# Graph kernel of four layer pairs: in-degrees counted after the first sort, attention scores spread by a product, one shared block for all stages

## The chip, the cores and the metric

One core of a Trainium2 chip runs the whole program in one launch. The metric is the device time of the program in microseconds. The kernel before takes 6226.33 us (median of three runs, 6206.16 to 6261.21).

## What is computed

The reference takes 3125 nodes of 256 features (f32) and a list of 53125 directed edges, and applies four pairs of a graph layer and a feed-forward layer.

- Layer 0: rows are scaled to unit length (`H`), a graph convolution with the degree norms `dinv[src] * dinv[dst]`, and beside it a global term `beta / n * (H @ (H.T @ H) @ W_V)`; then a mixture of four experts, whose gate is an attention of 4 heads over a second graph, of 2048 nodes and 32768 edges.
- Layer 1: a graph convolution, an attention of one head, and a mixture of dense experts.
- Layer 2: an attention of four heads with 64 channels each, a batch norm, an attention of one head, and a mixture with routing.
- Layer 3: two neighbour sums with linear layers and batch norms, and a routed mixture.

An attention scores an edge from node s to node d with leaky_relu(es[s] + ed[d]), takes the maximum over the edges that reach d, and sums exp(score - maximum) * h[s] over them, divided by the sum of these weights. `h` is the features times W; es and ed are h times two vectors.

## The kernel before, in words

Nodes lie in 25 tiles of 128. Each graph becomes a dense table of counts in HBM: cell (s, d) holds the number of edges from s to d, 3200 x 3200 in f32 for the first graph (`table1`), 2048 x 2048 for the second (`table2`). Neighbour sums are then matmuls with blocks of these tables, and an attention reads beside them a mask (`far`), which is a large number wherever there is no edge.

The front of the program, in order: the stage "start" sets constants on POOL, writes the diagonal of ones into both tables by DMA, and sorts the first edge list on DVE with a bitonic network (`sort_edges`; steps across partitions go through PE and a copy on ScalarE), so that equal edges are counted once. In the gaps of this sort the in-degrees are counted (class `InDegrees`): one-hots of the low 7 bits and of the high bits of every destination, made by DVE in bf16 (`dve_low`, `dve_high`) or by ScalarE (`act_low`), multiplied on PE in 26 slices of 16 chunks (`pe_sum`). Once cells and counts are there, POOL writes the counts into `table1` by 416 indirect DMAs (line 457, `scatter1`). While it does, the other engines compute attention weights, the layer norm `l0g_ln`, the gram matrix `l0g_gram` (lines 2515 to 2530), `dinv`, and the products `l0g_w` (line 2581) and `l0g_z` (line 2582). Then "sort2" sorts the second edge list, POOL scatters it by 256 indirect DMAs, and `aggregate_as_landed` (`l0g_agg`) reads `table1` group by group: DVE cuts the counts to exact ones (line 1134), PE sums neighbours with two halves of the features of different weight (line 1081) and turns the counts (line 1098), ScalarE makes a 0/1 mask from the turned block (line 1057), DVE multiplies it to the large number (line 1120), and ScalarE's queue stores it as the mask `far`. Each sum leaves PSUM in two additions on DVE (lines 1109 and 1114).

An attention (`gat`) has three stages before the change. `product_nm` multiplies all 25 tiles by W, extended with the columns of es and ed (line 782), and DVE stores the result (lines 1781, 1784). `score_rows` turns the es columns into rows: each score is split into three bf16 parts, turned on PE (line 1221) and spread over 128 partitions by a matmul with ones (line 1233), with copies by ScalarE and DVE. Then `attend` (one head) or `attend_heads` (four) runs. It begins with "looks": for one destination tile, DVE adds the row of es scores to the mask rows and takes the maximum (line 1717 or 1490), 3200 or 2048 elements. The class `Looks` says which are done up front and which later beside the sums. POOL makes the "tops", the shift of each destination, from the looks of the first span of four tiles (lines 1613 to 1628 or 1350 to 1366), and only then do the scores' exponents and the sums over neighbours begin.

Every stage is one program per engine. Up to the experts of layer 0 all stages stand in one block (class `Stretch`): at a stage's end, SP, PE, ScalarE and DVE add to a semaphore and wait for all four (`meet`), and POOL runs through on its own program. Behind that, each stage has its own block with its own end and a barrier of all engines (lines 114 and 116), after which its semaphores are cleared and used again.

## Time and profile before

| | |
|---|---|
| runs | 6226.33 us median (6206.16 to 6261.21) |
| profiled execution | 6226.04 us, span 6224.3 us |
| mean granted clock of TensorE | 0.847 of full speed |
| busy share of the span | PE 70%, PE weight loads 46%, DVE 53%, ScalarE 35%, POOL 20% |
| HBM | 733.36 MB by DMA, 118 GB/s over the span |

The chain of work that ended last covers only the last stage, so the profile is read stage by stage. In the rows, PE is the matmul engine and PEld its weight loads, ACT is ScalarE, POOL is GpSimd, SP the queue that issues loads; a small q behind a name is the engine's sequencer. "issue" as the releaser of an idle time means that the engine waited for nothing that the profile shows. An f32 matmul of two steps is recorded as four matmuls and four weight loads per tile (100 for 25 tiles), a transpose or a bf16 matmul as one, and a few per cent of the records are missing.

### The profile page before, as it was taken

What the parts mean: (1) busy time and instruction counts of PE and PEld (TensorE: products, weight loads), DVE (VectorE), ACT (ScalarE), POOL (GpSimd) and SP (SyncE); (2) the same over time, 40 slices, a digit from 0 to 9 for tenths busy, and PEclk for the clock granted to TensorE, in tenths of its full rate; (3) what the DMA queues carried; (4) which work ended last, traced back from release to release, by engine and by line L of the source; (5) the groups of instructions that cost most, each with busy time, mean ns of one, the idle gap of its engine ahead of it and who ended that gap; (6) DMA issues with size and microseconds to landing.
All of it is one profiled execution on the core that took longest, in us unless ns stands there. A gap on an engine that the chain in (4) does not pass through costs nothing. (4 is left out here: it accounts for less than half of the span.)

```text
span 6224.3 us, 59790 instructions
## 1 busy us (share of the span) xinstructions
PE 4387.5 (70%) x18528; PEld 2884.3 (46%) x18528; DVE 3277.3 (53%) x6398; ACT 2156.4 (35%) x4165; POOL 1223.2 (20%) x1470
## 2 busy tenths in 40 slices
PE   1222136769947849687999769899769587989557
PEld 1111124547741137575777612322357455756346
DVE  8400063461159874785111489898688535453513
ACT  5100012231138810453222258788545311021212
POOL 1566616610013100110000021111011111000042
PEclk9855567889968879897999879899889798999778
DMA  9100013531164445553000044444155333734176
GB/s 355 61 1 1 1 43 127 166 96 39 45 200 159 126 162 187 185 179 74 0 0 0 26 152 160 129 158 149 62 195 173 107 108 114 223 125 139 70 207 209
DMA packets 460071, 733.36 MB, mean 118 GB/s; under 512 B 114081, under 2 KB 258974, under 8 KB 453004
## 3 DMA queue, kind: packets, MB, share of 16 engines
q1 hardware_dynamic: 410012, 690.18, 33.6%
q0 software_dynamic: 30096, 19.30, 1.1%
q10 hardware_dynamic: 19680, 20.48, 1.0%
q8 instruction: 131, 2.15, 0.1%
q14 instruction: 152, 1.25, 0.1%
HBM read 587.26 MB, written 147.21 MB: 118 GB/s over the span
## 5 line engine op out<-in xcount | busy, mean ns | idle before, releaser
L1425 PE MATMUL l2g_a_agg_acc<-all_x,l2g_a_h 128*65 128x512 f32 (+1 forms) x1400 | 644.0, 584 | 23.9 <-ACT l2g_a_agg_flat L1450 21.1
L457 POOL DMA_INDIRECT table<-first_count,first_cell x416 | 405.8, 975 | 345.6 <-DVE first_cell L403 170.4
L1523 DVE SCALAR_TENSOR_TENSOR all_x<-all_x,l2g_a_agg_counts 128x512 f32<-128x512 f32 (+1 forms) x700 | 404.8, 626 | 116.2 <-ACT all_x L1473 115.4
L1462 ACT ACTIVATE l2g_a_agg_z<-l2g_a_agg_z 128x512 f32<-128x512 f32 (+1 forms) x700 | 344.3, 537 | 141.3 <-PE l2g_a_agg_z L1405 116.2
L1473 ACT ACTIVATE all_x<-l2g_a_agg_z 128x512 f32<-128x512 f32 (+1 forms) x700 | 353.3, 567 | 0.1
L924 PE MATMUL l3g_agg_acc<-l3g_agg_halves,l3g_agg_exact 128*128 128x512 f32 x1250 | 304.6, 398 | 53.0 <-DVE l3g_agg_exact L977 48.1
L2014 DVE SCALAR_TENSOR_TENSOR all_x<-l1f_moe_py,l1f_gate,all_x 128x256 f32 x200 | 96.7, 484 | 445.4 <-PE l1f_moe_py L1971 445.4
L457 POOL DMA_INDIRECT table<-all_count,all_cell x256 | 268.5, 1049 | 236.4 <-DVE all_cell L403 116.3
L1425 PEld LDWEIGHTS l2g_a_agg_acc<-all_x,l2g_a_h 128*65 128x65 f32 x1400 | 169.3, 144 | 286.4 <-issue 206.5
L1660 PE MATMUL l1g_gat_agg_acc<-l1g_gat_h,l1g_gat_agg_p 128*128 128x257 f32 x1250 | 281.7, 385 | 21.0 <-DVE l1g_gat_agg_p L1749 14.2
L1660 PE MATMUL l2g_b_agg_acc<-l2g_b_h,l2g_b_agg_p 128*128 128x257 f32 x1250 | 281.9, 385 | 19.6 <-DVE l2g_b_agg_p L1749 12.8
L924 PEld LDWEIGHTS l3g_agg_acc<-l3g_agg_halves,l3g_agg_exact 128*128 128x128 f32 x1250 | 237.5, 191 | 115.7 <-DVE l3g_agg_exact L977 48.7
L1998 ACT ACTIVATE l1f_moe_hid<-l1f_moe_ph,l1f_vec 128x640 f32<-128x640 f32 x160 | 141.5, 884 | 425.5 <-PE l1f_moe_ph L1985 425.5
L1660 PEld LDWEIGHTS l1g_gat_agg_acc<-l1g_gat_h,l1g_gat_agg_p 128*128 128x128 f32 x1250 | 236.2, 192 | 63.8 <-DVE l1g_gat_agg_p L1749 21.5
L1660 PEld LDWEIGHTS l2g_b_agg_acc<-l2g_b_h,l2g_b_agg_p 128*128 128x128 f32 x1250 | 236.2, 192 | 62.6 <-DVE l2g_b_agg_p L1749 20.3
L1057 ACT ACTIVATE l0g_agg_mask<-l0g_agg_pt,first_unit 128x512 bf16<-128x512 f32 (+3 forms) x175 | 106.3, 640 | 297.5 <-remote 151.3
L2094 DVE TENSOR_TENSOR l0f_moe_part<-l0f_moe_py,l0fw_b 128x256 f32<-128x256 f32 x100 | 42.5, 425 | 305.1 <-PE l0f_moe_py L2071 305.1
L1098 PE MATMUL l0g_agg_pt<-all_ident,l0g_agg_exact 128*128 128x128 f32 x625 | 113.9, 326 | 124.6 <-ACT l0g_agg_mask L1057 95.3
L977 DVE TENSOR_SCALAR l3g_agg_exact<-l3g_agg_counts 128x640 fp32r<-128x640 f32 x250 | 123.3, 493 | 147.7 <-PE l3g_agg_acc L924 142.1
L1985 PE MATMUL l1f_moe_ph<-l1f_xt,l1f_w 128*128 x640 | 189.9, 452 | 0.0
L1971 PE MATMUL l1f_moe_py<-l1f_w,l1f_moe_hid 128*128 128x256 f32 x800 | 179.7, 380 | 5.3 <-ACT l1f_moe_hid L1998 5.3
L1985 PE MATMUL l1f_moe_ph<-l1f_moe_hid,l1f_w 128*128 128x320 f32 x640 | 179.3, 433 | 5.3 <-ACT l1f_moe_hid L1998 5.3
(796 smaller groups left out, 9282.1 us busy)
## 6 DMA issues: line engine op xcount, KB each, us to landing
l3g_agg_counts<-table SPq DMA_DIRECT2D x250, 320.0 KB, 3.4
l2g_a_agg_counts<-table SPq DMA_DIRECT2D x300, 256.0 KB, 4.3
table<-counting_eye_rows SPq DMA_DIRECT2D x25, 1600.0 KB, 38.3
l0g_agg_counts<-table SPq DMA_DIRECT2D x125, 320.0 KB
l1g_agg_counts<-table SPq DMA_DIRECT2D x125, 320.0 KB, 3.4
l2g_a_agg_mask<-far SPq DMA_DIRECT2D x50, 800.0 KB, 4.3
l1g_gat_agg_counts<-table SPq DMA_DIRECT2D x150, 256.0 KB, 4.0
l2g_b_agg_counts<-table SPq DMA_DIRECT2D x150, 256.0 KB, 3.9
```

The source lines that it names most:

```text
L457: pool.indirect_dma_start(self.table, bass.IndirectOffsetOnAxis(ap=self.cell[:, b, p:p + 1], axis=0), self.count(b, p), None, bounds_check ...
L924: last = pe.matmul(acc[:, to % n_banks, :], exact[:, i % n_exact, j * P:(j + 1) * P], halves[:, k, :], start=(k == 0), stop=False, skip_gr ...
L977: dve.tensor_scalar(exact[:, i % n_exact, :], counts[:, i % n_ring, :], WHOLE, None, ALU.min).then_inc(counts_set, 1)
L1098: last = pe.transpose(pt[:, at % 2, (piece - 4 * q) * P:(piece - 4 * q + 1) * P], exact[:, (block_at[u] + kk) % n_exact, j * P:(j + 1) * P ...
L1425: pe.matmul(to, rhs(t, r * per + h), p[:, u % n_p, 0:n], start=(t == 0), stop=(t == nt - 1), skip_group_check=True).then_inc(summed, 1)
L1462: act.activation(z[:, u % nz, 0:n], z[:, u % nz, 0:n], ACT.Relu, scale=1.0 - SLOPE).then_inc(bent, 1)
L1473: act.activation(p[:, u % n_p, 0:n], z[:, u % nz, 0:n], ACT.Exp).then_inc(exp_ready, 1)
L1523: dve.scalar_tensor_tensor(out=w, in0=w, scalar=1.0, in1=counts[:, b % n_counts, 0:n], op0=ALU.min, op1=ALU.mult).then_inc(weighted, 1)
L1660: last = pe.matmul(acc[:, j, 0:width], p[:, u % n_p, j * P:(j + 1) * P], rhs(t, 0), start=(t == 0), stop=(t == nt - 1), skip_group_check=True)
L1971: last = pe.matmul(py[:, ny % 4, 0:D], hid[-1][:, e % nh[-1], k, tt * P:(tt + 1) * P], last_w[:, e, k, :], start=(k == 0), stop=(k == k_la ...
L1985: last = pe.matmul(ph[:, nb % 2, j, 0:half], w[:, e, k, m * P:(m + 1) * P], rhs, start=(k == 0), stop=(k == kk - 1))
L1998: act.activation(hid[kind][:, e % nh[kind], m, :].rearrange("p (j n) -> p j n", j=2), ph[:, nb % 2, :, 0:half], func, bias=bias[:, e, m:m ...
```

## The change

- In-degrees. The counting leaves the first sort. `InDegrees` now works in 13 slices of 32 chunks, with one-hots of the low 6 bits (128 x 2048) and of the high bits (128 x 1600), which DVE alone makes, from f32 to bf16. The parts and the first eight high one-hots stand on DVE in the gram's stage; a new stage `in_degrees` follows it with the other five high ones, 13 low ones, 416 bf16 matmuls (64 weight columns, 50 moving ones), and two f32 matmuls that join the halves.
- The first aggregate. ScalarE makes the mask with its final factor at once (positive now, so looks subtract it), and DVE's product is gone. The exact counts come from an operation of two inputs in all groups but the last. In the last group PE adds both halves of the features into the same columns, so that one addition on DVE remains.
- Attentions. `product_nm` and `score_rows` become one stage, `scores_and_looks`. The scores of the first head (or the first two) are computed as rows by a product with a weight column copied 128 times; ScalarE takes all results out of PSUM; DVE does the first looks (6, 12 or 16, `looks.ahead`) beside PE's product with W. The scores of heads 2 and 3 are spread as before, by split, turn and ones, now with bf16 turns. The masks of these looks are loaded in this stage.
- Blocks. After the experts of layer 0 a second `Stretch` is opened, in which POOL takes part in each meeting, and a real block end comes only when 104 semaphores are used up.

The core of the diff:

```diff
@@ class Stretch
+    ROOM = 104
     def semaphores(self, cx, name, names):
+        if self.used + len(names) > self.ROOM:
+            self.__exit__(None, None, None)
+            self.__enter__()
...
     def meet(self):
-        met, arrived = self.met, 4 * self.meetings
+        met, arrived = self.met, (4 if self.apart else 5) * self.meetings
...
+        if not self.apart:
+            @self.block.gpsimd
+            def _(pool):
+                pool.drain().then_inc(met, 1)
+                pool.wait_ge(met, arrived)
@@ sort_edges, on DVE
         mark(dve.tensor_reduce(o.carry[:], c.odd_signs[:], AX, ALU.add))
-        if indeg is not None:
-            dve.sem_inc(step, 1)
-            n += 1
-            indeg.dve_parts(dve, ids[1])
-            more(dve)
-            dve.tensor_copy(indeg.slim_lane[:], indeg.lane[:]).then_inc(indeg.parted, 1)
-            dve.wait_ge(indeg.parted, 9)
-            for _ in range(4):
-                indeg.dve_high(dve)
...
@@ new stage after the gram
+def in_degrees(nc, c, indeg, degree):
...
+            @block.vector
+            def _(dve):
+                for i in range(indeg.slices):
+                    if i >= indeg.EARLY:
+                        indeg.dve_high(dve, i).then_inc(high_made, 1)
+                    if i >= 2:
+                        dve.wait_ge(summed, i - 1)
+                    indeg.dve_low(dve, i).then_inc(low_made, 1)
+                dve.wait_ge(summed, indeg.slices)
...
+            @block.tensor
+            def _(pe):
+                for i in range(indeg.slices):
+                    if i >= indeg.EARLY:
+                        pe.wait_ge(high_made, i - indeg.EARLY + 1)
+                    pe.wait_ge(low_made, i + 1)
+                    for k in range(n):
+                        last = pe.matmul(sums[:, 0:2 * T], indeg.low_hot[:, i % 2, k, :], indeg.high_hot(i)[:, k, :],
+                                         start=(i == 0 and k == 0), stop=(i == indeg.slices - 1 and k == n - 1),
+                                         skip_group_check=True)
+                    last.then_inc(summed, 1)
...
@@ the gram's stage, on DVE
+                indeg.dve_parts(dve, dst, parted)
+                for i in range(indeg.EARLY):
+                    indeg.dve_high(dve, i)
                 dve.wait_ge(gram_ps, 1)
...
@@ aggregate_as_landed
                         act.activation(mask[:, u % 2, q * 512:q * 512 + n], pt[:, (quad_at[u] + q) % 2, 0:n], ACT.Relu,
-                                       bias=unit[:, 0:1], scale=-1.0).then_inc(quad_read, 1)
+                                       bias=unit[:, 0:1], scale=FAR).then_inc(quad_read, 1)
...
+                                for half in range(2):
+                                    last = pe.matmul(acc[:, j, 0:D], exact[:, i % n_exact, j * P:(j + 1) * P],
+                                                     halves[:, k, half * D:(half + 1) * D], start=(kk == 0 and half == 0),
+                                                     stop=(end and half == 1), skip_group_check=True)
...
-                        dve.tensor_scalar(exact[:, i % n_exact, :], counts[:, i % n_ring, :], WHOLE, None, ALU.min
-                                          ).then_inc(counts_set, 1)
+                        if sg + 1 < len(LANDS):
+                            dve.scalar_tensor_tensor(out=exact[:, i % n_exact, :], in0=counts[:, i % n_ring, :], scalar=WHOLE,
+                                                     in1=counts[:, i % n_ring, :], op0=ALU.min, op1=ALU.min
+                                                     ).then_inc(counts_set, 1)
...
-                    if u:
-                        make_mask(u - 1)
...
@@ scores_and_looks, in the place of product_nm and score_rows
+            @block.tensor
+            def _(pe):
+                pe.wait_ge(wide_set, per)
+                for i, (o, q) in enumerate(first):
+                    if i >= 2:
+                        pe.wait_ge(es_out, i - 1)
+                    t, n = quads[q]
+                    for k in range(KD):
+                        last = pe.matmul(es_ps[:, i % 2, 0:n * P], wide[:, o, k, :], fm[:, k, t * P:(t + n) * P],
+                                         start=(k == 0), stop=(k == KD - 1))
+                    last.then_inc(es_done, 1)
+                for t in range(T):
+                    if t >= 4:
+                        pe.wait_ge(stored, t - 3)
+                    for k in range(KD):
+                        last = pe.matmul(acc[:, t % 4, 0:width], fm[:, k, t * P:(t + 1) * P], wx[:, k, :],
+                                         start=(k == 0), stop=(k == KD - 1))
+                    last.then_inc(done, 1)
...
+            @block.scalar
...
+                for i, (o, q) in enumerate(first):
+                    spread(i, o, q)
+                for t in range(T):
+                    act.wait_ge(done, t + 1)
+                    ps = acc[:, t % 4, 0:width]
+                    if t < nt:
+                        act.activation(ec[:, :, t], ps[:, w_cols:width], ACT.Copy)
...
+            @block.vector
...
+                for o in range(per):
+                    dve.tensor_copy(wide[:, o], over_last(wx[:, :, w_cols + o], P)).then_inc(wide_set, 1)
+                for n in range(n_split):
+                    look(n)
+                if heads > 1:
+                    split_scores()
+                for n in range(n_split, looks.ahead):
+                    look(n)
```

## Rows read from the trace of the kernel before

**Rows 1.** The page's line of busy time, share of the span and instructions.
```profile
PE 4387.5 (70%) x18528; PEld 2884.3 (46%) x18528; DVE 3277.3 (53%) x6398; ACT 2156.4 (35%) x4165; POOL 1223.2 (20%) x1470
```
**Rows 2.** Windows: stretch, length, busy time, clock, DMA share (dinv, l0g_w, l0g_agg).
```profile
463.00:484.00 21.00, 1.40 (x7) 1.22 (x7) 2.81 (x20) 0.23 (x1) 14.71 (x16) 0.50 0.02 0
484.00:701.00 217.00, 43.70 (x101) 27.29 (x102) 12.08 (x25) 0.00 (x0) 149.28 (x154) 0.52 0.02 1
...
895.00:1311.00 416.00, 286.43 (x1300) 216.75 (x1300) 209.34 (x486) 114.18 (x200) 268.55 (x256) 0.84 0.46 148
```
**Rows 3.** Line 457, the indirect DMAs: count, min/median/max ns, first and last start.
```profile
L457 POOL DMA_INDIRECT table<-first_count,first_cell x416: 970/972/1337, 197.9 to 777.9; - x139
L457 POOL DMA_INDIRECT table<-all_count,all_cell x256: 967/973/2057, 895.1 to 1282.5; - x128
```
**Rows 4.** Timeline (start, length, engine, line, operation, idle before) behind the first scatter.
```profile
784.47 10.28 PE L782 MATMUL l0g_z_acc<-early_gw,early_xt 128*128 128x256 f32 x36 [0.74 <-DVE first_z L2582]
...
795.55 0.43 DVE L321 SCALAR_TENSOR_TENSOR counting_x<-counting_ends 128x256 f32<-128x256 int32 x1 [0.34 <-DVEq L101]
```
**Rows 5.** Groups by line, 484 to 701 us: count, busy us, mean ns, idle before, releasers.
```profile
L782 PE MATMUL l0g_w_acc<-early_w,early_xt 128*128 128x256 f32 x100 | 43.6, 596 | 121.0 <-issue 79.4 <-DVE first_h L2581 22.6 <-ACTq L96 19.0
```
**Rows 6.** Timeline of l0g_ln: two of ScalarE's nine copies of turned tiles.
```profile
248.22 0.60 ACT L747 ACTIVATE early_xt<-l0g_ln_pt 128x512 f32<-128x512 f32 x1 [3.70 <-remote]
...
285.13 0.60 ACT L747 ACTIVATE early_xt<-l0g_ln_pt 128x512 f32<-128x512 f32 x1 [5.05 <-remote]
```
**Rows 7.** Windows over the products h of l0f_gat, l1g_gat, l2g_a.
```profile
1787.60:1809.50 21.90, 21.50 (x100) 21.41 (x100) 6.25 (x50) 0.00 (x0) 0.00 (x0) 0.50 0.00 1
2471.50:2495.80 24.30, 23.71 (x100) 20.01 (x100) 12.28 (x50) 0.00 (x0) 0.00 (x0) 0.93 0.00 1
3522.10:3546.90 24.80, 24.18 (x100) 20.10 (x100) 12.43 (x50) 0.00 (x0) 0.00 (x0) 0.93 0.00 1
```
**Rows 8.** Timeline of l1g_gat: score rows, a look, first and last top operation.
```profile
2496.55 0.20 DVE L1183 COPY l1g_gat_rows_both<-l1g_gat_ec 128x25 f32<-128x25 f32 x1 [0.73 <-PEq L116]
...
2509.85 3.49 DVE L1717 CUSTOM_DVE_ANT_0 l1g_gat_agg_junk<-l1g_xt,l1g_gat_agg_mask 128x3200 bf16<-128x3200 f32 x1 [4.98 <-DMA l1g_gat_agg_mask<-far]
...
2524.99 3.54 POOL L1613 TENSOR_TENSOR l1g_gat_agg_top<-l1g_gat_agg_smax,l1g_gat_ec 128x4 f32<-128x4 f32 x1 [18.82 <-DVE l1g_gat_agg_smax L1717]
...
2535.09 0.21 POOL L1628 TENSOR_TENSOR l1g_gat_agg_cols<-l1g_gat_agg_rest,l1g_gat_agg_mid 128x8 f32<-128x8 f32 x1
```
**Rows 9.** Timeline: the last operation on the first tops in l0f_gat and l2g_a.
```profile
1870.14 0.21 POOL L1366 TENSOR_TENSOR l0f_gat_agg_cols<-l0f_gat_agg_top,l0f_gat_agg_mid 128x8 f32<-128x8 f32 x1
...
3626.16 0.21 POOL L1366 TENSOR_TENSOR l2g_a_agg_cols<-l2g_a_agg_top,l2g_a_agg_mid 128x8 f32<-128x8 f32 x1
```
**Rows 10.** Timeline of the start, on DVE: first part, wait for constants, first sorting step.
```profile
5.17 0.37 DVE L508 TENSOR_SCALAR counting_whole<-counting_ends 128x416 int32<-128x416 int32 x1
...
24.44 0.29 DVE L334 CAST counting_slim_lane<-counting_lane 128x256 bf16<-128x256 f32 x1 [14.45 <-POOL counting_places L2422]
...
28.41 0.47 DVE L339 TENSOR_SCALAR counting_x<-counting_x,counting_carry 128x512 f32<-128x512 f32 x1
```
**Rows 11.** Groups by line, 24 to 210 us: the in-degrees inside the first sort.
```profile
L536 DVE TENSOR_TENSOR first_h<-counting_slim_low,counting_slim_lane 128x2048 bf16<-128x2048 bf16 x13 | 29.7, 2283 | 0.0
...
L558 PE MATMUL sorting_sums<-first_z,first_h 128*128 128x25 bf16 x416 | 14.9, 184 | 66.8 <-ACT first_h L549 62.8 <-DVE first_h L536 4.0
...
L527 DVE TENSOR_TENSOR first_z<-counting_slim_high,counting_slim_lane 128x800 bf16<-128x800 bf16 x13 | 12.6, 984 | 0.0
```
**Rows 12.** Groups by line, 894 to 1311 us: the first aggregate.
```profile
L1098 PE MATMUL l0g_agg_pt<-all_ident,l0g_agg_exact 128*128 128x128 f32 x625 | 113.9, 326 | 124.6 <-ACT l0g_agg_mask L1057 95.3 <-issue 29.3
L1057 ACT ACTIVATE l0g_agg_mask<-l0g_agg_pt,first_unit 128x512 bf16<-128x512 f32 (+3 forms) x175 | 106.3, 640 | 297.5 <-remote 151.3 <-PE l0g_agg_pt L1098 93.3 <-issue 52.8
...
L1134 DVE TENSOR_SCALAR l0g_agg_exact<-l0g_agg_counts 128x640 fp32r<-128x640 f32 x125 | 53.7, 488 | 3.1 <-DMA l0g_agg_counts<-table 2.4 <-issue 0.7
L1120 DVE TENSOR_SCALAR l0g_agg_mask<-l0g_agg_mask 128x3200 bf16<-128x3200 bf16 (+2 forms) x30 | 26.1, 871 | 123.9 <-ACT l0g_agg_mask L1057 106.0 <-issue 17.8
```

More of the change, by code:

```diff
@@ L276, in _ @@
         cur = (n_local // 2 + 1) % 2
-        if indeg is not None:
-            act.wait_ge(indeg.low_ready, 1)
-            more(act)
-            for k in range(indeg.first):
-                indeg.act_low(act, k)
         for m in range(1, 8):
@@ L552, in pe_sum @@
-    def pe_sum(self, pe, eng, k, first=False, last_one=False):
-        n, i = self.SLICE, (self.of_dve if eng == "dve" else self.of_act)[k]
-        pe.wait_ge(self.hot[eng], k + 1)
-        pe.wait_ge(self.high_made, i // 2 + 1)
-        for c in range(n):
-            last = pe.matmul(self.sums[:, 0:T], self.low_hot[eng][:, k % 2, c, :], self.high_hot[:, i * n + c, :],
-                             start=(first and c == 0), stop=(last_one and c == n - 1), skip_group_check=True)
-        last.then_inc(self.used[eng], 1)
+            dve.wait_ge(parted, n)
@@ new lines, in scores_and_looks, with _ @@
+def scores_and_looks(nc, tag, c, fm, wx, w_cols, heads, nt, h, ec, tail, src_rows, ed_parts, ones, es_rows, looks, far, mask,
+                     junk, smax):
+    n_mask, n_pad, per = mask.shape[1], nt * P, looks.per
+    ch = w_cols // heads
+    width = w_cols + 2 * heads
+    quads = [(t, min(4, nt - t)) for t in range(0, nt, 4)]
+    rounds = heads // 2
+    first = [(i, q) for i in range(per) for q in range(len(quads))]
+    later = [(i, q) for i in range(per, heads) for q in range(len(quads))]
+    lanes, pitch = 4, 32
+    rows = lanes * pitch
+    n_split = min(8, looks.ahead)
+    per_round = 12
+    with Scope(nc, tag) as s:
+        wide = s.sb("wide", [P, per, KD, P])
+        if heads > 1:
+            slim_ident = s.sb("slim_ident", [P, P], BF16)
+            cols = s.sb("cols", [P, rounds, nt, lanes, pitch], BF16)
+            both = s.sb("both", [P, 3 * heads, nt])
+            high = s.sb("high", [P, 3 * heads, nt], BF16)
+            mid = s.sb("mid", [P, 3 * heads, nt], BF16)
+            rest = s.sb("rest", [P, 3 * heads, nt])
+            pt = s.ps("pt", [P, 2, 1024], BF16)
+        es_ps = s.ps("es", [P, 2, 512])
+        acc = s.ps("acc", [P, 4, 512])
+        with stage(nc, tag, *[f"mask_in{k}" for k in range(n_mask)], "wide_set", "es_done", "es_out", "done", "stored", "seen",
+                   "set", "step", "split", "turned", "copied") as (block, *sems):
+            mask_in = sems[:n_mask]
+            wide_set, es_done, es_out, done, stored, seen, set_, step, split, turned, copied = sems[n_mask:]
+            @block.sync
+            def _(sp):
+                for k in range(looks.ahead // per):
+                    if k >= n_mask:
+                        sp.wait_ge(seen, (k - n_mask + 1) * per)
+                    to = looks.all[k * per][0]
+                    sp.dma_start(mask[:, k % n_mask, :], far[to * P:(to + 1) * P, :]).then_inc(mask_in[k % n_mask], 16)
@@ L1280, in attend_heads @@
     slim = width <= 32
[L1281 removed]
+    nz, n_mask = 5, mask.shape[1]
     n_p = ring if isinstance(ring, int) else ring.shape[1]
[L1283 removed]
     nb = nt
@@ L1367, in _ @@
                     pool.sem_inc(tops_ready, 1)
-                    if beside is not None:
-                        scatter, start, end = beside
-                        scatter.run(pool, *[start + (end - start) * (sp + i) // len(spans) for i in range(2)])
             @block.tensor
@@ L1511, in finish @@
                         last.then_inc(back_read, 1)
-                for n in [*range(looks.at[1]), *looks.after.get(-1, ())]:
-                    look(n)
                 for u in range(n_batches * per):
@@ L1788, in gat @@
+        scores_and_looks(nc, tag + "_h", c, fm, c.wx[tag], w_cols, heads, nt, h, ec, tail, src_rows, ed_parts, ones, es_rows,
+                         looks, far, mask, junk, smax)
         if heads > 1:
             attend_heads(nc, tag + "_agg", c, table, far, nt, heads, ch + 1, lambda t, i: h[:, t, i, :], es_rows, ec, src_rows,
-                         ed_parts, out, eps, n_counts, lag, ring, beside)
+                         ed_parts, out, eps, n_counts, lag, ring, spans, looks, mask, junk, smax)
```

454 lines of the change are left out of this document (199 added, 255 removed).

## The prediction, made before the changed kernel ran

> **What bounds the kernel now.** I read the busy line of the page first: PE is busy for 70% of the span, DVE for 53%, POOL for 20% [rows 1]. No engine is full, so each part of the change is priced in the stage where it stands, by the wait that ends last there. The second view is a table of windows over the front of the kernel [rows 2], beside the line of the indirect DMAs [rows 3]. POOL scatters the first edge list from 197.9 to 777.9, 416 DMAs, 1.40 us each. While it does, PE is far slower than its work: 101 matmul records hold 43.7 us of work in the 217 us of l0g_w, at a granted clock of 0.52 [rows 2]. Right after it l0g_z does 36 records in 10.28 us, 0.29 each, and sort2 follows at 795.6, so the front ends 17 us behind the scatter [rows 4]. I call the slow stretch the crawl. Two prices of it: 217/101 = 2.15 us for a record (one weight load, one matmul) of an f32 product, most of whose wait is put to "issue", that is to nothing that the profile shows [rows 2, 5]; and for a transpose 1.15 us, since ScalarE starts nine copies of four transposes between 248.22 and 285.13, 36.91 us for 32 [rows 6]. The third view is the opening of each attention, in windows and timelines: from the first matmul of h to the last POOL operation on the tops, the sums over neighbours have not begun. That takes from 2471.5 to 2535.3 (63.8 us) in l1g_gat, which l2g_b repeats; from 3522.1 to 3626.4 (104.2) in l2g_a; from 1787.6 to 1870.4 (82.7) in l0f_gat [rows 7 to 9].
>
> **Part A, in-degrees leave the sort.** DVE's parts of the in-degrees begin at 5.17, then DVE waits 14.45 us for POOL's constants, and the sort's first step comes at 28.41 [rows 10]. Without them it can come near 5.3: -23 us. The 13 low one-hots of 2.28 us and nine high ones of 0.98 [rows 11] lay mostly in gaps in which DVE waited for PE's turn and ScalarE's copy; I take 8 of their 38.5 us as exposed (bounds 2 and 38). So scatter1 starts 31 us earlier, near 167, and ends near 748 at its present pace; the layernorm and the gram move with it, and the gram's end, 463 today [rows 2], comes near 432.
>
> The new stage then puts 416 bf16 pairs on PE inside the crawl. They cost PE 14.9 us of matmul time in the sort [rows 11]; no row shows such a pair in the crawl. The nearest is the transpose, a single pass, 1.15 us; the f32 record, 2.15, bounds it from above, and half a transpose, 0.5, from below. At 1.15, (748 - 432)/1.15 = 275 pairs are done when the scatter ends. The other 141 go at DVE's pace: for each 32 pairs a low one-hot of 2048 elements, 2.2 us, and a high one of 1600, 1.75 to 1.97 by twice the 800 [rows 11], so 0.125 us a pair, 18 us. The tail (copy, two matmuls, degree) takes some 4, dinv perhaps 6 of its 21 [rows 2], l0g_w and l0g_z 24 each by the 23.71 us that as many records take in l1g_gat's h [rows 7]. Sort2 starts at 748 + 18 + 4 + 6 + 48 = 824 instead of 796: **+28**. At 2.15 a pair, 147 are done and 269 remain, 34 us: +44. At 0.5 all are done at 640; dinv and 42 records of l0g_w pass under the scatter, and sort2 starts near 786: -10.
>
> DVE's one-hots now stand beside POOL's scatter, 26 operations, some 52 us. In the second scatter, with DVE busy for 209 of 416 us [rows 2], a DMA takes (1282.5 - 895.1)/256 = 1.51 us against 1.40 [rows 3]: 29 us for 209, so 52 us of DVE would cost the scatter **+7** (bounds 0 and +52). What such a hold looks like is seen at the tops: a POOL operation on four columns takes 3.54 us beside a look of 3.49, one on eight 0.21 after the looks [rows 8]. The Trainium skill ("SBUF — State Buffer", section "Who interferes with whom") says that a VectorE operation with two SBUF inputs holds off a GpSimd operation that reads SBUF, for its whole length. By it the one-hots would count in full, +52 in place of +7. The rows of the tops agree with it; the pace of the second scatter is milder.
>
> **Part B, the first aggregate.** DVE's 30 mask products (26.1 us) go, and half of the last group's additions; the exact counts of 115 blocks become an operation with two inputs, about 0.71 us at the low one-hot's rate for 640 elements, instead of 0.49 [rows 11, 12], 25 us more. DVE is busy for half of that window [rows 2], so none of it is on the path by itself. PE waits 95.3 us for ScalarE's mask pieces, while ScalarE waits 297.5 itself, half of it on "remote" [rows 12]; a shorter chain from mask to store can give some back. The last group's matmuls become 50 more of half the width, some 5 us. I take **-7**, bounds -60 and +20.
>
> **Part C, four attentions.** One head: the scores' product is 14 f32 matmuls of 512 columns, 28 records; 23.71 us for 100 records of 258 columns [rows 7] gives 0.47 each, 13 us, plus 1 to start. Six looks follow at 3.64 (3.49 and what lies between two), done at 36.5; PE's product with W needs its 23.7 after the first 13, so 37. ScalarE's two copies a tile, under 0.6 and 0.3 (512 elements take 0.60 [rows 6]), stay inside PE's 0.95. The tops of the next stage then take 13 short POOL operations and a memset, 4.2. With a meeting, 37.5 + 0.35 + 4.2 = 42 instead of 63.8: **-22**, twice. l2g_a: two heads' scores are 56 records, 26 us; eight looks end at 51.5, PE's product at 50; the split of the scores is some 30 DVE operations at 0.2 [rows 8], 6; then ScalarE copies 14 turned pieces at some 0.85 and 14 spread ones at 0.60, 20, so 77, and 5 for the tops: 82 instead of 104: **-22**. l0f_gat, whose h ran at a clock of 0.50 against 0.93 [rows 7]: 16 records of 0.94 are 15 us, h 21.5 more, the split to 43, eight looks of 2.44 to 62, tops 5.5: 68 instead of 82.7: **-15**. Sum **-81**. If the scores' product ran at the lower clock in the other three too, 13 + 26 + 13 would be lost: -29. If the looks began to overlap better than I chain them, -95.
>
> **Part D, shared blocks.** A block end shows as an idle of 0.73 us ahead of the next stage [rows 8], a meeting of the shared block as 0.34 [rows 4]. Of 67 block ends four go with the merged stages (in C), and some remain where the semaphores run out; 56 x 0.35 = **-20**. POOL joins each meeting now; if its drain makes them as dear as a block end, 0.
>
> **Sum.** The profiled execution took 6226.0 us, the median is 6226.3, so nothing is shifted. 28 + 7 - 7 - 81 - 20 = -73: **6153 us**.
>
> **Rivals.** (1) The crawl is lighter for bf16 pairs: -10 in place of +28, 6115. For it: their matmuls are the shortest; against: the transposes are as simple and take 1.15. (2) The scores' product runs at the lower clock in every attention: 6205. For it: l0f_gat's 0.50; against: 0.93 in two others. (3) The aggregate was held by its mask chain, -55 in place of -7: 6105. For it PE's 95.3 us, against it that ScalarE idles three times as long. (4) POOL is held off by the one-hots for their whole length, +52 in place of +7: 6198. For it the tops' rows, against it the second scatter. (5) Slower: the crawl does not end with the scatter's last issue. Its place is the rest of the in-degrees behind it: 141 pairs at 1.15 in place of 0.125, +144, so 6297, and l0g_w and l0g_z would add to that. It turns the sum positive once 73 us are lost, about half of those pairs. Against it: l0g_z's 36 records at 0.29 us, within 7 us of the scatter's last issue [rows 3, 4].
>
> **Chances.** Forecast 0.45, (1) 0.15, (2) 0.14, (3) 0.08, (4) 0.11, (5) 0.05, something else 0.02. A measurement of this kernel tells about 1% from no change, 62 us, so faster is below 6164. By the bounds of A and B the forecast's own case spreads by some 20 us, and three in ten of it end above 6164: faster 0.32 + 0.15 + 0.08 + 0.05 from the near ends of (2) and (4) = 0.60; slower 0.05 + 0.01 = 0.06; within 1% 0.34. The range 6085 to 6210 holds the forecast and the first four rivals and leaves out (5) and the far bounds.
>
> **What would show it.** Right: the sort's first step near 5; the scatter's first DMA near 167; the in-degrees' pairs 1.1 us apart until the scatter ends and 0.12 after; sort2 between 815 and 835; looks while PE multiplies by W, and POOL's tops at 0.2 us each; meetings of 0.35. Wrong: sort2 before 800 or after 850; a clock of 0.5 in l1g_gat's scores; POOL's DMAs over 1.45 us apart; the aggregate of layer 0 under 390 us.

## The result, and the profile after

The changed kernel took 6009.93 us in the median of ten runs (5904.34 to 6104.92); the kernel before, in ten runs on the same chip, 6224.21. By the medians that is 214 us less, 3.4%. The ratio is 0.957 (95% interval 0.951 to 0.963): faster by 4.3%, some 270 us, where 73 had been forecast, and by either measure below the forecast range of 6085 to 6210. The ratio leaves out runs more than 1.5% above the fastest; seven of the changed kernel's ten are such runs, the profiled one (span 6028.2 us) is another, and what makes them longer is shown below.

The page's busy line of the changed kernel hardly differs from [rows 1]:

```profile
PE 4398.1 (73%) x18640; PEld 2894.8 (48%) x18640; DVE 3236.9 (54%) x6106; ACT 2119.6 (35%) x4158; POOL 1188.6 (20%) x1467
```

The engines do the same work; what went is waiting, so it has to be looked for by stage. Against the span of before (6224.3) the changed kernel's is 196.1 us shorter: 85.0 up to the end of the experts of layer 0 (1703.6 before, 1618.7 after), 84 in the four attentions, each from its first operation to its last (20.5 in l0f_gat, 20.4 in l1g_gat, 24.5 in l2g_a, 18.5 in l2g_b), and the other 27 in the ends of blocks and in l1f_moe (some 7). The last two are near the forecast's 81 and 20. The first was forecast at +28 (parts A and B together).

The front in windows (columns as in [rows 2]; the busy times are those of PE, PEld, DVE, ACT and POOL, in this order, with the number of instructions behind each): the gram with DVE's first one-hots, the in-degrees, dinv with l0g_w, PE's work on l0g_z, DVE's last stores of l0g_z with sort2, the first aggregate.

```profile
250.00:297.00 47.00, 26.14 (x108) 22.01 (x108) 20.03 (x16) 2.17 (x4) 34.44 (x31) 0.77 0.02 1
297.00:335.00 38.00, 23.98 (x417) 22.57 (x417) 35.45 (x19) 0.00 (x0) 30.81 (x19) 0.52 0.02 2
335.00:373.00 38.00, 26.80 (x110) 22.79 (x110) 14.77 (x46) 0.23 (x1) 25.94 (x27) 0.81 0.02 1
373.00:462.00 89.00, 37.91 (x100) 24.69 (x100) 7.30 (x18) 0.00 (x0) 62.23 (x64) 0.58 0.02 1
462.00:698.00 236.00, 16.33 (x53) 10.73 (x53) 73.65 (x281) 5.40 (x14) 162.88 (x166) 0.50 0.02 1
711.00:1225.00 514.00, 288.63 (x1326) 221.73 (x1326) 202.72 (x402) 107.54 (x176) 308.24 (x306) 0.73 0.36 116
```

There is hardly a crawl where the one-hots are. The gram's 108 records, spread over 157 us in the kernel before (290.0 to 447.4), are done in 27 (266.9 to 293.8); the 416 pairs take 37. Behind the one-hots the crawl comes back: PE takes 89 us for the 100 records of l0g_z, DVE's stores of them go on to 516, and sort2, now beside the scatter, takes 182 us (517.4 to 698.9) instead of 99 (795.6 to 894.7). So it is not the scatter alone that decides whether the others crawl. The timeline shows who does it, and where sort2 starts (start, length, engine, line, operation, idle before):

```profile
298.29 1.90 POOL L429 DMA_INDIRECT table<-first_count,first_cell  x1 [0.30 <-issue]
299.26 8.89 DVE L489 TENSOR_TENSOR first_h<-counting_low,counting_lane 128x2048 bf16<-128x2048 f32 x4
300.50 1.90 POOL L429 DMA_INDIRECT table<-first_count,first_cell  x1 [0.30 <-issue]
...
301.60 1.90 PE L521 MATMUL indeg_sums<-first_z,first_h 128*64 128x50 bf16 x32 [0.30 <-DVE first_h L489]
...
389.00 0.42 DVE L2608 TENSOR_SCALAR first_z<-l0g_z_acc 128x256 f32<-128x256 f32 x1 [3.11 <-remote]
...
394.66 0.42 DVE L2608 TENSOR_SCALAR first_z<-l0g_z_acc 128x256 f32<-128x256 f32 x1 [5.23 <-remote]
...
517.42 0.43 DVE L311 SCALAR_TENSOR_TENSOR counting_x<-counting_ends 128x256 f32<-128x256 int32 x1 [1.20 <-issue]
```

Beside a one-hot a POOL transfer takes 1.90 us instead of the 0.97 of [rows 3], and in as long PE does 32 pairs. Some 85 us later, when POOL goes at its own pace, DVE's stores of l0g_z come 5.66 us apart, four f32 products each.

### The profile page after: what moved, and what is told of

The parts are those of the page before. It is cut to its first block and busy times, and to the rows that moved or that the text cites. A ratio compares the mean times of both kernels' runs of the same rounds, so it can differ in the third digit from the quotient of the medians.

```text
span 6028.2 us, 58871 instructions
## 1 busy us (share of the span) xinstructions
PE 4398.1 (73%) x18640; PEld 2894.8 (48%) x18640; DVE 3236.9 (54%) x6106; ACT 2119.6 (35%) x4158; POOL 1188.6 (20%) x1467
## 5 line engine op out<-in xcount | busy, mean ns | idle before, releaser
L429 POOL DMA_INDIRECT table<-first_count,first_cell x416 | 430.2, 1034 | 326.9 <-DVE first_cell L377 148.8
L243 PE MATMUL sorting_pt<-counting_turn_signs,counting_x 128*128 128x128 f32 x84 | 23.1, 448 | 263.3 <-DVE counting_x L297 146.0
L1074 PEld LDWEIGHTS l0g_agg_pt<-all_ident,l0g_agg_exact 128*128 128x128 f32 x625 | 82.8, 164 | 259.1 <-ACT l0g_agg_mask L1025 223.0
```

Source lines behind the costliest of these rows:

```text
L429: pool.indirect_dma_start(self.table, bass.IndirectOffsetOnAxis(ap=self.cell[:, b, p:p + 1], axis=0), self.count(b, p), None, bounds_check ...
L1074: last = pe.transpose(pt[:, at % 2, (piece - 4 * q) * P:(piece - 4 * q + 1) * P], exact[:, (block_at[u] + kk) % n_exact, j * P:(j + 1) * P ...
```

## The experiments

Four theories stood at the start. H: DVE's two-input one-hots hold POOL's transfers off, and while they do the other engines run. D: any busy DVE does that. R: the gain comes from the work that left the sort. S: the runs differ by the granted clock. The first four kernels ran on a chip on which the kernel before took 6104.74 us (11 runs); their ratios are to that, and are compared with each other.

**The changed kernel again.** No edit.

> The changed kernel once more, to see which stages its spread (5904 to 6105 us) lies in. Theory H (the front: while POOL issues indirect DMAs unhindered, PE, DVE and ScalarE get on slowly, and DVE operations with two SBUF inputs, which hold POOL off, let them run at full speed): the stages behind l0g_agg last the same within 3 us each, and the whole difference lies between the gram and the end of l0g_agg, where the slow stretch begins and ends at other times. Rival S (the spread is one of the clock): every PE-bound stage is longer or shorter by the same share.

Measured: 5888.42 us (two runs), ratio 0.965 (0.959 to 0.972), span 5878.9. The windows of PE's l0g_z, of DVE's last stores of it with sort2, of the first aggregate and of the experts (from PE's first matmul to its last):

```profile
360.00:400.00 40.00, 28.77 (x100) 20.34 (x100) 7.22 (x17) 0.00 (x0) 27.74 (x30) 0.83 0.02 1
400.00:566.00 166.00, 16.59 (x54) 10.76 (x53) 74.48 (x283) 6.04 (x16) 116.09 (x118) 0.51 0.02 1
577.00:953.00 376.00, 270.98 (x1325) 212.43 (x1325) 204.42 (x404) 106.66 (x176) 257.23 (x244) 0.85 0.49 158
1005.00:1467.00 462.00, 367.27 (x1440) 282.10 (x1440) 42.48 (x100) 64.63 (x81) 121.58 (x125) 0.88 0.09 28
```

and the experts in the first profile:

```profile
1273.00:1619.00 346.00, 345.20 (x1440) 273.52 (x1440) 42.45 (x100) 64.78 (x81) 0.00 (x0) 1.00 0.11 37
```

The spread of the runs lies in the front and the experts: PE's l0g_z 40 us against 89, sort2 135 (430.6 to 565.8) against 182, the aggregate 376 against 514, counted from PE's first sum. H, which expected no difference behind the aggregate, missed the experts. Here they lie beside the second scatter (807.0 to 1179.6) and take 462 us; in the first profile that scatter lay beside the aggregate, and they take 346. So of the 272 us by which the aggregate ends earlier here, 152 are left at the experts' end. From the end of the experts on (1466.7 and 1618.7) the two profiles need 4412.2 and 4409.5 us. S falls.

**The holds alone.** The kernel before with 26 two-input operations of DVE in the stage of the gram, on scrap, and nothing of the change:

```diff
+                for i in range(26):
+                    if i:
+                        dve.wait_ge(held, i)
+                    dve.tensor_tensor(flat[:, 4352:6400], flat[:, 0:2048], flat[:, 2048:4096], ALU.max).then_inc(held, 1)
```

> The kernel before with 26 DVE operations of two SBUF inputs (128x2048 f32, some 2.2 us each, results unused) added in the gram's stage, ahead of DVE's copy; nothing else changed. Theory H: POOL's DMAs come 1.6 us apart or more beside them, PE does the gram in about 30 us, DVE's copy comes at about 355 instead of 443 us, l0g_w runs fast at its beginning, sort2 starts at 500 to 680 instead of 796, and the total falls by 40 to 120 us. Rival R (the gain in the front comes from the in-degrees having left the sort, and DVE's work has no part in it): PE goes on at some 1.6 us a record, the copy stays at 443, total 6226 within 30 us.

**The same with one input.** 26 reductions of the same length in their place:

```diff
+                for i in range(26):
+                    dve.tensor_reduce(flat[:, 6000 + i:6001 + i], flat[:, 0:2048], AX, ALU.max)
```

> As the run with 26 operations of two inputs, but with 26 DVE reductions of one SBUF input (128x2048 f32 to one column). Theory H: one input does not hold POOL off, so nothing changes: DVE's copy of the gram at 443, total 6226 within 30 us. Rival D (any busy DVE lifts the slow stretch): the same gain as with two inputs, 40 to 120 us.

Measured: with the holds 6014.44 us, ratio 0.986 (0.981 to 0.991); with the reductions 6080.35, 0.993 (0.988 to 0.997), runs from 6016.68 to 6190.34. The windows from 290 to 340 us, first with the holds, then with the reductions:

```profile
290.00:340.00 50.00, 14.90 (x70) 12.77 (x68) 49.25 (x23) 0.00 (x0) 41.32 (x20) 0.69 0.01 0
```

```profile
290.00:340.00 50.00, 16.91 (x29) 7.89 (x28) 46.49 (x22) 0.00 (x0) 35.31 (x38) 0.53 0.02 0
```

and the transfers in them (count, min/median/max ns), in the same order:

```profile
L457 POOL DMA_INDIRECT table<-first_count,first_cell x20: 2020/2022/2634, 291.2 to 338.3; - x20
```

```profile
L457 POOL DMA_INDIRECT table<-first_count,first_cell x38: 970/971/973, 289.0 to 339.7; - x38
```

DVE is as busy in both. Two inputs stretch POOL's transfers to 2.02 us, one input leaves them at 0.97; PE starts 70 matmuls in the one, which end the gram's first part by 305 us, and 29 in the other. The gram's copy comes at 341.7, behind the last hold, and at 387.5 us; sort2 begins at 439 with the holds, earlier than the 500 to 680 expected, and ends at 591 and 872. So H stands: needless work on DVE made the kernel before faster by 1.4%, and R falls for the front, since nothing had left the sort here. D falls for the pace of POOL and PE, which these windows compare on one chip.

The times do not settle D by themselves. H expected the reductions to change nothing, but they are 0.7% faster than the kernel before, and three of their nine runs (6016.68 to 6028.60) are as short as those with the holds; the profile is of the longest, 6190.34 us, and no trace of the three was kept. Nor was a profile of the kernel before kept on this chip: that of [rows 1], with the copy at 442.9 and sort2's end at 894, is from a chip on which it took 120 us more. So what the reductions gained stays open.

**Part A alone**, without the new aggregate, attentions and shared blocks: the kernel before with the new in-degrees and nothing else (core of the edit).

```diff
-                indeg.dve_low(dve, 2 * m - 2)
-                indeg.dve_high(dve)
...
+                indeg.dve_parts(dve, dst, parted)
+                for i in range(indeg.EARLY):
+                    indeg.dve_high(dve, i)
...
+    in_degrees(nc, c, indeg, degree)
```

> The kernel before with only the in-degrees moved behind the gram (the sort, the new stage, the gram's stage); aggregate, attentions and blocks as before. Theory H: gram in 30 us, the in-degrees' 416 pairs in 40, l0g_w in 25, sort2 starts near 500 and overlaps with the scatter; total 6226 - 85 = 6140 (6040 to 6180 with the spread). My prediction's step: pairs at 1.15 us until the scatter ends, sort2 at 824, total 6226 + 28 + 7 = 6261.

Measured: 5993.78 us, 0.983 (0.978 to 0.988); gram copy 283.1, sort2 from 435 to 558, as in the repeated changed kernel (283.2; 431 to 566). By the medians on that chip part A is worth 111 us, about half of the whole change's 216.

**All but part A**: the same edit taken back in the changed kernel, so that the in-degrees stand in the sort again. Here and for the paced kernels below the kernel before took 6215.34 us on the same chip (6212.66 beside those with the short fillers).

> The changed kernel with its first part taken back: the in-degrees are again counted beside the first sort (bfloat16 one-hots, half of them by ScalarE), the aggregate's short mask chain, the attentions' product and the blocks stay. Theory H (the vector engine's two-input one-hots hold the gather-and-scatter queue of POOL off and the instructions of the other engines run meanwhile): the front of the span is that of the kernel before, the gram's copy near 440 us, the second sort's end near 890 us, and only the attentions and blocks gain, 84 + 27 = 111 us: ratio 0.982 (0.978 to 0.986). Theory R (the gain of the front came from the new aggregate or from the code's new places, not from the in-degrees): the front stays short, gram copy near 290 us, ratio 0.96.

Measured: 6125.9 us, 0.988 (0.981 to 0.994), span 6130.6. The front is that of before (gram copy 428.4, sort2's end 891), so R falls in the form expected there, that the aggregate or the new places made the short front; the ratio lies above both expectations, nearer H's 0.982. A part of what is missing is in the front: PE's last matmul of the experts comes at 1719.8, 17 us later than in the kernel before. The first aggregate from its first operation to its last is

```profile
892.00:1325.00 433.00, 286.52 (x1350) 218.64 (x1350) 213.93 (x431) 114.94 (x201) 263.56 (x256) 0.81 0.44 141
```

433 us against the 416 of [rows 2], both beside the second scatter: the new aggregate gave nothing here. The run of part A alone and the repeated changed kernel compare the two aggregates where they begin beside the first scatter, the old one first:

```profile
558.00:974.00 416.00, 292.09 (x1300) 221.28 (x1300) 211.58 (x487) 115.00 (x202) 282.44 (x272) 0.82 0.46 148
```

```profile
566.00:953.00 387.00, 279.65 (x1350) 215.41 (x1350) 214.72 (x431) 114.20 (x201) 265.18 (x252) 0.85 0.49 158
```

There, also from the first operation on, it is 29 us shorter. One profile against one both times: what the new aggregate is worth stays open.

**POOL's pace.** If POOL starves the others, it must be enough to slow POOL. In the kernel before, a filler behind each of the first 256 transfers:

```diff
+            if j in self.paced:
+                if j - self.paced[0] + self.base > 0:
+                    pool.wait_ge(self.filled, j - self.paced[0] + self.base)
+                pool.memset(self.scrap, 0.0).then_inc(self.filled, 1)
```

> The kernel before, and in its first scatter POOL writes a scrap row of one partition and 512 elements (near 0.5 us, as its like at the start of the span) behind each of the first 256 of 416 indirect transfers; nothing else is changed. Theory P (it is the pace at which POOL issues its indirect transfers that starves the other engines; anything that lowers that pace lifts the crawl, whoever holds POOL off): gram copy from 443 us to under 350 us, l0g_w from 146 us to under 40 us, the second sort's end from 894 us to under 680 us, though the scatter ends 256 x 0.5 = 130 us later, near 910 us; the time falls by 0 to 80 us. Theory H in its narrow form (only a two-input operation of the vector engine does it, by what it does to the shared port): the crawl stays, gram copy over 420 us, second sort's end over 850 us, scatter end near 910 us, the time is the same or up to 60 us more.

Measured: 6099.77 us, 0.982 (0.976 to 0.987), 116 us less where 80 at most had been expected. Then the dose, with shorter fillers, one run each:

> As the kernel before with 256 paced transfers, but POOL's filler is 2 elements long, near 0.1 us instead of 0.5 us. In the kernel before one transfer follows the other every 1.28 us, of which it is busy 0.97 us. Theory P (the share of time that POOL leaves free between its indirect transfers is what counts): 0.1 us goes into the gap that is there, the crawl stays, gram copy over 400 us (443 us without, 270 us with the 0.5 us filler), second sort's end over 800 us (894 and 424 us). Rival Q (it is enough that some other instruction of POOL comes between two transfers, however short): gram copy near 270 us, second sort's end near 430 us.

> As the kernel before with 256 paced transfers, with a filler of 192 elements, near 0.25 us. Theory P: half the dose gives a part of the relief, gram copy between 275 and 380 us, second sort's end between 450 and 750 us, the first scatter's end between 790 and 860 us. Rival T (there is a sharp point under which the crawl doesn't lift at all): gram copy over 400 us; or it lifts wholly already: gram copy near 270 us.

Measured: 6077.14 and 6038.62 us. The timelines give the step from one transfer to the next; here with the brief, the half and the whole filler, after the kernel before.

```profile
499.30 0.97 POOL L457 DMA_INDIRECT table<-first_count,first_cell  x1 [0.30 <-issue]
500.58 0.97 POOL L457 DMA_INDIRECT table<-first_count,first_cell  x1 [0.30 <-issue]
```

```profile
314.30 0.97 POOL L458 DMA_INDIRECT table<-first_count,first_cell  x1 [0.22 <-issue]
315.27 0.09 POOL L464 MEMSET all_scrap<- 1x2 bf16 x1
315.57 0.97 POOL L458 DMA_INDIRECT table<-first_count,first_cell  x1 [0.21 <-issue]
```

```profile
313.33 0.97 POOL L458 DMA_INDIRECT table<-first_count,first_cell  x1 [0.17 <-issue]
314.29 0.25 POOL L464 MEMSET all_scrap<- 1x192 bf16 x1
314.70 0.97 POOL L458 DMA_INDIRECT table<-first_count,first_cell  x1 [0.17 <-issue]
```

```profile
315.15 0.97 POOL L458 DMA_INDIRECT table<-first_count,first_cell  x1 [0.17 <-issue]
316.12 0.52 POOL L464 MEMSET all_scrap<- 1x512 bf16 x1
316.81 0.97 POOL L458 DMA_INDIRECT table<-first_count,first_cell  x1 [0.17 <-issue]
```

Steps of 1.28, 1.27, 1.37 and 1.66 us; gram copy at 442.9, 362.1, 272.5 and 269.9; sort2's end at 894, 700, 430 and 424. The filler of 0.25 us, which adds 0.10 to the step, lifts the crawl in these stages as far as the one of 0.52, where P had expected a part of the relief. The windows of l0g_z and of sort2 with the half filler:

```profile
306.00:329.00 23.00, 21.85 (x100) 18.87 (x100) 9.53 (x25) 0.00 (x0) 18.68 (x33) 1.00 0.02 2
329.00:430.00 101.00, 16.46 (x53) 10.74 (x53) 70.97 (x275) 5.76 (x15) 81.49 (x133) 0.51 0.02 1
```

l0g_z takes 23 us and sort2 101, as sort2 took when no scatter ran beside it (99), while 16 and 66 transfers start. So an edit of POOL's program alone is enough, and H in its narrow form falls. But the brief filler lifts somewhat under half of the crawl at a step that is most often unchanged, so P as expected there, by POOL's free time alone, is not borne out either. Two reservations: with the pauses that come now and then, the first 256 transfers of that run take 1.44 us each against 1.41 in the kernel before; and the edit holds two things, the filler and a wait of POOL's sequencer for the filler before it, which no run takes apart.

**A drain instead of a filler** was to tell that apart:

> As the kernel before, and POOL's sequencer waits, behind each of the first 256 transfers of the first scatter, until POOL has done it (a drain); there is no filler, and nothing else is changed. Theory Q2 (the sequencer that works ahead of POOL is what starves the others: in the kernel before its moves came every 0.52 us while a transfer was still being issued, in the run with the brief filler one came behind each transfer): gram copy under 380 us, second sort's end under 720 us, as with the brief filler (362 and 700 us), or lower, at a step near 1.3 us. Theory P (what counts is the time that POOL's engine leaves free or spends on something else than a transfer): at an unchanged step of 1.28 us the crawl stays, gram copy over 420 us, second sort's end over 850 us; if the drain lengthens the step to 1.38 us or more, the crawl lifts as with the filler of 0.25 us (273 and 430 us), and the two can't be told apart.

Measured: 6495.66 us. The drain lengthened the step to 2.97 us and lifted the crawl (gram copy 267.2, sort2's end 422), but the scatter ended at 1245 instead of 779. As its expectation said of such a step, it tells nothing apart. Why 0.09 us in a gap that is there anyway helps stays open.

**The changed kernel, paced.** First the second scatter alone, then 40 transfers of the first too, then all with the half filler:

```diff
+        scatter1.paced, scatter1.scrap, scatter1.filled = range(136, 176), scrap[:], filled
+        scatter2.paced, scatter2.scrap, scatter2.filled = range(256), scrap[:], filled
```

> The changed kernel, and in its second scatter POOL writes a scrap row of one partition and 512 elements behind each of the 256 indirect transfers; nothing else is changed. In the profile of the repeated changed kernel the experts ran from 1049 to 1467 us, 417 us against 326 us in the kernel before, and 131 us of them lay beside the second scatter. Theory P: the paced scatter ends near 1180 + 130 = 1310 us, still ahead of the mask that reads it, the experts take 326 to 350 us, and the end of the first aggregate comes earlier too: the time falls by 50 to 100 us, to 5790 to 5840 us where the repeated run gave 5888 us, ratio to the kernel before 0.948 to 0.957. Theory H in its narrow form: the experts crawl for as long as the scatter runs, to 1310 us, and the time grows by some 60 us, ratio near 0.975.

> As the kernel with the paced second scatter, and 40 transfers of the first scatter (the 137th to the 176th, which go out while l0g_z runs) are paced as well: nothing else is changed. Theory P: l0g_z takes 40 us in every run (88 us in the profiled slow run, 40 us in the fast one), the second sort never starts inside the crawl, so the runs lie closer together than the changed kernel's 200 us; the first scatter ends 20 us later, near 825 us. Time equal to the kernel with the paced second scatter within 20 us in the median, and a highest run under 1.02 times its lowest. Theory S (the runs differ by what the clock grants, not by the front): the spread stays as wide as the changed kernel's.

> The changed kernel with the filler of 192 elements (near 0.25 us) behind every transfer of both scatters. Theory P with a wholly lifted crawl at this dose: the first scatter ends near 830 us, the first aggregate follows what has landed and ends some 100 us behind it, near 930 to 960 us, the experts take 327 us, time 5700 to 5760 us, about that of the kernel with 40 and 256 fillers of 0.5 us (5722 us). With a partly lifted crawl: experts 340 to 400 us, time 5760 to 5850 us.

Measured: 5818.14 us, ratio 0.934 (0.926 to 0.942), runs 5763.72 to 5854.74; 5722.12, 0.921 (0.915 to 0.926), runs 5703.00 to 5727.73; 5727.04, 0.922 (0.915 to 0.928), runs 5717.03 to 5738.84. Windows of the second (PE's l0g_z, sort2, aggregate, experts):

```profile
366.00:402.00 36.00, 26.30 (x100) 19.16 (x100) 9.80 (x26) 0.00 (x0) 27.16 (x33) 0.91 0.02 1
402.00:506.00 104.00, 16.45 (x53) 10.74 (x53) 71.41 (x274) 5.79 (x15) 81.68 (x99) 0.52 0.02 1
524.00:930.00 406.00, 272.34 (x1327) 211.86 (x1325) 201.96 (x400) 106.04 (x176) 301.65 (x324) 0.81 0.46 147
981.00:1327.00 346.00, 345.08 (x1440) 273.40 (x1440) 42.49 (x100) 64.72 (x81) 239.70 (x325) 1.00 0.12 37
```

The experts take 346 us beside the scatter, not 462 as in the repeated changed kernel, and the runs lie within 0.5%, where the changed kernel's lie within 3.4%. With the second scatter alone paced, the profiled run still had PE's l0g_z at 73 us and sort2 at 195 (510.4 to 705.5), and its aggregate ended at 1004.5 instead of 929.6, so the 40 transfers are worth more than the 20 us within which the two were expected to agree. All three are faster than the changed kernel; the second and third cannot be told from each other. In the third the experts take 370 us (961.6 to 1331.8), so beside the second scatter this filler did not lift the crawl wholly, or something else took the 24 us; its aggregate ends at 903.3, earlier than expected.

## Why the prediction was wrong, point by point

- **The sort's start: right.** Its DVE step with the carry comes at 5.03 us, forecast 5.3:

```profile
5.03 0.72 DVE L320 TENSOR_SCALAR counting_x<-counting_x,counting_carry 128x512 f32<-128x512 f32 x1
```

- **8 us of one-hots exposed in the sort: wrong, 0.** The scatter starts at 175.0, 22.9 us earlier than in [rows 3], not 31.
- **The gram's end near 432, and the pairs at 1.15 us: the step that failed.** The pairs were priced by the transposes of [rows 6], which stood beside an idle DVE, though the change itself puts one-hots beside them. The gram was done by 294, with eight of the one-hots in its stage. The pairs took 37.1 us from first to last, 0.089 each, at the pace of DVE (the row of PE is that of the first 256 pairs):

```profile
L489 DVE TENSOR_TENSOR first_h<-counting_low,counting_lane 128x2048 bf16<-128x2048 f32 x13 | 29.1, 2282 | 0.3 <-SPq L91 0.3
...
L521 PE MATMUL indeg_sums<-first_z,first_h 128*64 128x50 bf16 x256 | 14.5, 224 | 6.2 <-DVE first_h L489 6.2
```

  So the first rival, the lighter crawl at 0.5 a pair, had the right sign by another cause and too small a size: it was put down to bf16, but the gram's f32 records run as freely beside the one-hots (108 in 27 us). With this step the front's +28 went wrong by its sign, -85 in this profile, while the attentions and blocks came out near their sum (111 for 101): the miss is this step and what followed from it. Both sides of the answer were on record: the tops of [rows 8] showed DVE holding POOL off, and [rows 2] showed PE at 1300 records in 416 us beside POOL's second scatter while DVE was busy for half of it, against 101 in 217 us beside an idle one. The prediction priced the hold as a cost to POOL (+7) and never asked what POOL, held off, stops doing to the others.
- **Sort2 from 824 us on: wrong.** It starts at 517 in the profiled run and at 431 in the repeated one, and so comes to lie beside the scatter, where it takes 182 or 135 us instead of 99. That gives back part of the gain, and the first aggregate, now begun beside the scatter too, gives back more. The two runs differ in this.
- **The scatter held by +7: too small, inside its bounds, and toward the rival that put it at +52.** The scatter's transfers of the changed and of the repeated kernel:

```profile
L429 POOL DMA_INDIRECT table<-first_count,first_cell x416: 969/972/2715, 175.0 to 782.4; - x139
```

```profile
L429 POOL DMA_INDIRECT table<-first_count,first_cell x416: 967/974/5002, 175.1 to 803.9; - x139
```

  From first to last 607.4 and 628.8 us against 580.0 in [rows 3]: 27 and 49 us more, sort2 and the aggregate beside it included. The Trainium skill ("DMA: Bandwidth & Descriptors", section "SWDGE vs HWDGE vs iDMA") says that GpSimd writes the descriptors of its transfers into SBUF, and that VectorE, in its 2-port mode, locks GpSimd out of it. In which mode an operation ran no run here shows. The traces show a hold by operations with two inputs (0.97 to 2.02 us a transfer) and none by the reductions (0.97). In the 50 us of the windows above 20 transfers started beside the holds and 38 beside the reductions; at 1.28 us a step the 18 missing ones are 23 us of DVE's 49, so by this estimate a hold cost POOL about half its length, and not the whole of it that the fourth rival counted.
- **The aggregate, -7: not confirmed.** It was 17 us longer in one comparison and 29 shorter in the other, one profile each, so the rival of the mask chain, which gave it 55 us, finds no support. Its counts with two inputs take 0.82 us, not 0.71.
- **The attentions, -81: right, 84.** From the first product of the scores to POOL's last operation on the tops l1g_gat takes 40.9 us (42 forecast, 63.8 before); the same opening takes 62.1 in l0f_gat (68 forecast), 78.1 in l2g_a (82) and 40.0 in l2g_b (42). Start and length:

```profile
2364.68 14.02 PE L1176 MATMUL l1g_gat_h_es<-l1g_xt,l1g_gat_h_wide 128*128 128x512 f32 x28 [4.42 <-DVE l1g_gat_h_wide L1273]
2378.53 21.96 PE L1183 MATMUL l1g_gat_h_acc<-all_l1g_gat_wx,l1g_xt 128*128 128x258 f32 x100
```

```profile
2397.43 3.49 DVE L1243 CUSTOM_DVE_ANT_0 l1g_gat_junk<-l1g_gat_es_own,l1g_gat_mask 128x3200 bf16<-128x3200 f32 x1
```

```profile
2401.91 0.20 POOL L1643 TENSOR_TENSOR l1g_gat_agg_top<-l1g_gat_smax,l1g_gat_ec 128x4 f32<-128x4 f32 x1
...
2405.32 0.21 POOL L1658 TENSOR_TENSOR l1g_gat_agg_cols<-l1g_gat_agg_rest,l1g_gat_agg_mid 128x8 f32<-128x8 f32 x1
```

  The product takes 14 us, the last look ends as PE's product with W does, and the tops take 0.2 us an operation instead of the 3.54 of [rows 8]. The scores' product ran at a granted clock of 0.78 here, 0.92 in l2g_a and 0.84 in l2g_b, and its 14 us are one more than forecast, so the rival of the lower clock falls.
- **The blocks, -20: near.** 27 us outside the front and the attentions, some 7 of them in l1f_moe.

The slower rival, that the crawl goes on behind the scatter, finds no support either. In the repeated changed kernel the second scatter ends at 1179.6 amid the experts; the windows before and after that:

```profile
1005.00:1180.00 175.00, 84.64 (x264) 57.51 (x264) 5.95 (x14) 13.88 (x17) 121.58 (x125) 0.70 0.04 8
1180.00:1467.00 287.00, 282.63 (x1176) 224.59 (x1176) 36.53 (x86) 50.75 (x64) 0.00 (x0) 0.99 0.12 39
```

PE is busy for 85 of 175 us beside it and for 283 of 287 behind it.

## What to carry to other kernels

Where one engine is slow and most of its waiting is put to "issue", look at what another engine does in the same window, and compare windows with and without a third engine at work before pricing a new stage there. An operation that holds POOL off is a cost to POOL and can be a gain to all others; both belong in the sum. Where POOL's transfers have time to spare, a filler of 0.25 us behind each is cheap: here, on two chips, the changed kernel had a ratio of 0.957 without and of 0.922 with it. Whether moving the in-degrees still gains anything once both scatters are paced no run shows.

## What the runs showed of the hardware that was not expected

- A train of POOL's indirect transfers, one every 1.28 us, slowed PE and DVE many times over, though it moved next to nothing (DMA share 0.02 in [rows 2]). l0g_w's 100 records took 146 us in the kernel before (483.9 to 629.5) and 25 with the half filler (280.5 to 305.1); sort2, mostly DVE's, 99 us without a scatter beside it and up to 195 with one.
- In that crawl it is the time between operations that grows. DVE's stores of l0g_z take 0.42 us there as elsewhere, but come 5.66 us apart; in the kernel before, the first 38 matmuls of the gram run in 10.48 us, and then single ones start 2.1 us apart, the idle time put to "issue":

```profile
290.00 10.48 PE L2515 MATMUL l0gg_pg<-first_h 128*128 128x256 f32 x38 [19.07 <-ACTq L96]
...
305.58 0.59 PE L2515 MATMUL l0gg_pg<-first_h 128*128 128x256 f32 x1 [1.72 <-issue]
307.68 0.59 PE L2515 MATMUL l0gg_pg<-first_h 128*128 128x256 f32 x1 [1.52 <-issue]
```

- 0.1 us more in the step, by a filler of 0.25 us, was enough to lift it from l0g_z and sort2; a filler of 0.09 us that left most steps as they were lifted somewhat under half. By what path POOL slows the others no run shows.
- A two-input operation of DVE of 2.29 us lengthened a transfer beside it from 0.97 to 2.02 us.
